# One of four partition copies of h2's first half moves from ScalarE to VectorE

### Which function is being tuned?

```python
e = jnp.stack([tbl_0[ids[:, 0]], ..., tbl_38[ids[:, 38]]], axis=1)   # 2048 x 39 fields x 16
h = x = e
for i, S in enumerate([128, 128, 128]):
    Wr = Ws[i].reshape(39, h.shape[1], S)
    out = relu(einsum('bfd,bgd,fgs->bsd', x, h, Wr) + bs[i][None, :, None])
    if i != 2:
        h, direct = out[:, :64], out[:, 64:]
    else:
        direct = out
    outs.append(direct)
z = sum(concatenate(outs, axis=1), axis=-1)
h = maximum(concatenate([z, dense_ctx], axis=1) @ W_top1 + b_top1, 0)
y = maximum(h @ W_top2 + b_top2, 0) @ W_top3
```

### Which lines change?

VectorE copies the first quarter of h2's first half to the fourth quarter; ScalarE leaves out step 3. A semaphore tells VectorE's own products that its copy is there, and the counts of `out1` go from nine to eight in a tile.

```diff
+H2_FINISHES = FINISHES - 1
...
+        h2a_copied = sem("h2a_copied")
...
                     if layer and c0 in (0, X_SLOTS):
-                        finished = 2 * QUARTERS if c0 else QUARTERS
-                        dve.wait_ge(out0 if layer == 1 else out1, FINISHES * j + finished)
+                        if layer == 1:
+                            dve.wait_ge(out0, FINISHES * j + (2 * QUARTERS if c0 else QUARTERS))
+                        else:
+                            dve.wait_ge(out1, H2_FINISHES * j + (2 * QUARTERS if c0 else QUARTERS) - 1)
+                            if c0 == 0:
+                                dve.wait_ge(h2a_copied, j + 1)
...
+            def copy_h2a(j):
+
+                dve.wait_ge(out1, H2_FINISHES * j + 1)
+                h = h_bank[h_place(j, H2_A)]
+                nc.vector.tensor_copy(h[P - QUARTER:P, 0:COLS[j]], h[0:QUARTER, 0:COLS[j]]).then_inc(h2a_copied, 1)
...
                 if owed:
                     make_lo(dve, *owed)
+                copy_h2a(j)
                 owed = products(j, 2)
...
                 for step in range(FINISHES_AT_ONCE):
-                    finish(j, 1, step)
+                    if step != QUARTERS - 1:
+                        finish(j, 1, step)
```

More of the change, by code:

```diff
@@ L593, in sum_layers01 @@
                 dve.wait_ge(out0, FINISHES * (j + 1))
-                dve.wait_ge(out1, FINISHES * (j + 1))
+                dve.wait_ge(out1, H2_FINISHES * (j + 1))
                 sum_tile(direct01[:, j % 2, 0:COLS[j]], 0, j)
+            def copy_h2a(j):
+                dve.wait_ge(out1, H2_FINISHES * j + 1)
+                h = h_bank[h_place(j, H2_A)]
+                nc.vector.tensor_copy(h[P - QUARTER:P, 0:COLS[j]], h[0:QUARTER, 0:COLS[j]]).then_inc(h2a_copied, 1)
             dve.wait_ge(x_again_made, 1)
@@ L721, in _ @@
                 if j:
-                    pe.wait_ge(out1, FINISHES * j)
+                    pe.wait_ge(out1, H2_FINISHES * j)
                 else:
@@ L738, in _ @@
                 if j == LAST:
-                    pe.wait_ge(out1, FINISHES * TILES)
+                    pe.wait_ge(out1, H2_FINISHES * TILES)
                 contract(j, 2, acc2, between=(lambda: top_layer2(0)) if j == LAST else None)
```

### Where does the old version spend its time?

How to read it: one execution, slowest core, us unless ns; L and a number is a source line. 1 busy time by engine, 2 the same in 40 slices (tenths; PEclk the granted TensorE clock), 3 DMA queues, 4 the chain that set the end, 5 groups by cost and what they waited for, 6 DMA issues and landing times.

```text
span 368.3 us, 4948 instructions; the slowest of 8 cores (362.1 to 368.3 us)
## 1 busy us (share of the span) xinstructions
PE 320.2 (87%) x1201; PEld 214.8 (58%) x1201; DVE 283.9 (77%) x299; ACT 243.8 (66%) x368; POOL 259.6 (70%) x181
## 2 busy tenths in 40 slices
PE   0055099989999999999999999999999999799997
PEld 0043086756556655665566566656665666459686
DVE  1321199799799989998999899999989995985610
ACT  0520466974997499749975997599659965972911
POOL 4777038989799979997999798776856583754320
PEclk9995559999999999999999999999999999899997
DMA  7746289699679669945695839283922420000000
GB/s 200 198 92 124 80 195 223 111 186 190 103 189 210 117 142 198 216 83 135 140 193 82 181 75 205 47 189 74 214 40 78 85 58 2 0 1 3 0 0 2
DMA packets 22945, 42.89 MB, mean 116 GB/s; under 512 B 15445, under 2 KB 17710, under 8 KB 20818
## 3 DMA queue, kind: packets, MB, share of 16 engines
q1 hardware_dynamic: 17590, 38.29, 48.6%
q10 hardware_dynamic: 2767, 3.62, 3.4%
q0 software_dynamic: 2560, 0.66, 2.8%
HBM read 41.89 MB, written 0.97 MB: 116 GB/s over the span
## 4 chain that ended last, share of the span: by engine, by line
PE 68%; ACT 16%; issue 6%; another core or an unknown queue 3%; DMA 3%; DVE 2%; ACTq 1%; POOL 0%; DVEq 0%; POOLq 0%
PE bank L663 28%; PE bank L652 25%; PE bank L640 12%; ACT bank L783 9%; ACT z_hi_pool L762 5%; DMA embedding_rows<-in_tables,table_row 2%; DVE z_pool L572 2%; PE bank L699 2%; ACT w_hi L797 1%; PE bank L686 1%; DMA ids_and_starts<-in_ids_and_starts 1%; ACTq L396 1%; ACT direct L773 1%; ACT z_hi_own L762 1%
## 5 line engine op out<-in xcount | busy, mean ns | idle before, releaser
L372 POOL TENSOR_TENSOR z_lo_pool<-z_pool,z_hi_pool 128x1024 fp32r<-128x1024 f32 (+4 forms) x96 | 182.1, 1903 | 60.0 <-ACT z_hi_pool L762 51.2
L663 PE MATMUL bank<-z_full,w_full 128*128 128x512 f32 (+6 forms) x318 | 133.2, 555 | 0.0
L762 ACT ACTIVATE z_hi_pool<-z_pool 128x1024 fp32r<-128x1024 f32 (+4 forms) x98 | 82.6, 860 | 54.2 <-DVE z_pool L572 47.8
L783 ACT ACTIVATE bank<-bank,b 32x512 f32<-32x512 f32 (+1 forms) x144 | 85.9, 597 | 37.5 <-remote 18.8
L572 DVE TENSOR_TENSOR z_pool<-x_wide,bank 128x1024 f32<-128x1024 f32 (+2 forms) x90 | 83.7, 954 | 19.7 <-ACT bank L783 19.6
L409 POOL DMA_INDIRECT embedding_rows<-in_tables,table_row x80 | 76.9, 961 | 30.1 <-DVE z_lo_pool L372 14.3
L663 PEld LDWEIGHTS bank<-z_full,w_full 128*128 128x128 f32 (+3 forms) x318 | 60.6, 193 | 45.2 <-issue 40.3
L652 PE MATMUL bank<-z_hi_pool,w_hi 128*128 128x512 f32 (+5 forms) x169 | 72.1, 431 | 8.2 <-ACT z_hi_pool L762 7.6
L572 DVE TENSOR_TENSOR z_full<-x_wide,bank 128x1536 f32<-128x1536 f32 (+5 forms) x45 | 70.7, 1571 | 0.7 <-PE bank L663 0.7
L652 PE MATMUL bank<-z_hi_pool,w_lo 128*128 128x512 f32 (+5 forms) x169 | 62.7, 375 | 0.0
L640 PE MATMUL bank<-z_lo_pool,w_hi 128*128 128x512 f32 (+5 forms) x169 | 60.8, 428 | 0.3 <-POOL z_lo_pool L372 0.3
(11 more groups left out here) (38 smaller groups left out, 156.2 us busy)
## 6 DMA issues: line engine op xcount, KB each, us to landing
x_wide<-x_rows SPq DMA_DIRECT2D x28, 640.0 KB
x_pairs<-x_rows SPq DMA_DIRECT2D x21, 390.0 KB
x_pairs<-x_rows SPq DMA_DIRECT2D x21, 156.0 KB
top<-in_W ACTq DMA_DIRECT2D x2, 1280.0 KB
x_base<-x_rows SPq DMA_DIRECT2D x21, 78.0 KB
embedding_rows<-in_tables,table_row POOLq DMA_INDIRECT x80
x_wide<-x_rows SPq DMA_DIRECT2D x4, 320.0 KB
x_pairs<-x_rows SPq DMA_DIRECT2D x6, 195.0 KB
```

What stands on the lines that cost most here:

```text
L372: eng.tensor_tensor(lo[r], z_of(kind, n)[r, m, cols], hi[r].bitcast(F32), ALU.subtract).then_inc(lo_made[kind], 1)
L663: ins = nc.tensor.matmul(acc[:, cols], w_of, z_full[r, n % FULL_RING, c - c0, cols], start=(c == 0), stop=(final and c == c1 - 1))
L762: nc.scalar.activation(z_hi[kind][r, n % HI_RING[kind], m, 0:COLS[j]], z_of(kind, n)[r, m, 0:COLS[j]], ACT.Copy).then_inc(hi_made[kind], 1)
L783: nc.scalar.activation(h[q * QUARTER:(q + 1) * QUARTER, cols], acc[src, cols], ACT.Relu, bias=bias[src, :]).then_inc(done, 1)
```

### What were the times without the change?

| what | before |
|---|---|
| time, median of 3 runs (lowest to highest) | 370.95 us (370.28 to 374.43) |
| the profiled execution: its time | 369.83 us |
| its span, slowest core (all cores) | 368.3 us (362.1 to 368.3) |
| TensorE matmul busy | 320.2 us, 87% |
| VectorE busy | 283.9 us, 77% |
| ScalarE busy | 243.8 us, 66% |
| GpSimd busy | 259.6 us, 70% |
| copies of ScalarE, line 783 | 144, together 85.9 us; one of 512 columns 0.64 us |
| share of the chain that ended last: TensorE, ScalarE, VectorE | 68%, 16%, 2% |

### What was predicted before the run?

TensorE was taken to bound the stretch, but for a gap at layer 2's start. Seven full tiles saving 3.5 to 4.6 us, the last perhaps 0.4 and the first nothing gave 366.8 us, range 365.2 to 370.2.

### What happened to the run time?

Change in run time: -1.4%.

The changed kernel took 365.86 us (median of 6 runs, 365.74 to 367.04). Its ratio to the kernel before is 0.9855, 95% interval 0.9822 to 0.9888: 1.1 to 1.8% faster. A second measurement of the same code on another chip gave 365.98 us and 0.9845 (0.9815 to 0.9875). The comparisons leave out runs that a disturbed die made longer.

A forecast was written before the change was run, and what follows sets the result against it.

The forecast's parts named there:

- The main cause: Before layer 2: ScalarE's last of four copies, 0.66 us, leaves the chain to product and rounding; all that follows comes 0.67 us earlier.
- TensorE's gap of 0.65 us in a tile: Where layer 2 begins, TensorE's next matmul could start at 169.65 but starts at 170.30 us; nearly all of this closes.
- VectorE's first product would come 0.67 us earlier: Layer 2's first product starts near 166.25 instead of 166.93 us, VectorE's copy ending near 166.1 as ScalarE's third copy does.
- a copy of 512 columns costs VectorE about 0.70 us: VectorE's copy, fitted into its 1.55 us idle time before the product, costs about as much as the 0.70 us product.
- seven tiles give 0.5 to 0.65 us each: The seven tiles of 512 columns together save 3.5 to 4.6 us.
- the first tile gives nothing: The first tile waits for weights and data, so the change saves nothing there.
- the way in which the whole change might fail: VectorE's copy starts late or, sharing a bank with ScalarE's writes, takes about 1.4 us; time stays at 371 us.
- the last tile gives perhaps 0.4 us: The last tile, half as wide as the others, saves perhaps 0.4 us.

### Why was the prediction right, and where a term was off?

The prediction gave 366.8 us in a range of 365.2 to 370.2; the kernel took 365.86 us, 1.45% (1.1 to 1.8%) less than before.

The main cause is the one it named: the fourth of four copies in a row left the chain from layer 1's end, over VectorE's first product of layer 2 and ScalarE's rounding of it, to TensorE's matmuls, and the wait at the end of that chain nearly closed. Two runs show it. With the loads of both engines unchanged, but ScalarE's copies reordered so that VectorE's product again waits for four of its operations, the kernel took 372.27 us, 0.6% more than before (0.2 to 0.9%). With a copy of nearly the same length (0.61 us) put back on ScalarE where it idles, it took 366.94 us, and a tile 35.9 us as in the changed kernel.

- That TensorE's gap of 0.65 us in a tile, where layer 2 begins, would nearly close: right. It is 0.05 us now, and a tile of 512 columns takes 35.87 instead of 36.47 us.
- That VectorE's first product would come 0.67 us earlier, its copy ending just as ScalarE's third does: 0.60 us. In the tile followed, VectorE's sums hold its copy until 163.18, so it ends at 163.88, and the product waits 0.21 us on it. Leaving the copy out made tiles 0.06 us shorter, so its lateness is worth no more than that.
- That a copy of 512 columns costs VectorE about 0.70 us, although ScalarE writes the same bank: right, 0.702 us, while ScalarE's copies stayed at 0.64 us. The Trainium skill, PSUM — Partial Sum Buffer, section "PSUM bank collisions raise a hardware error", says that two engines may use one bank at a time where they touch different quadrants of 32 partitions. The trace agrees, as nothing grew longer: VectorE reads partitions 0 to 31 and writes 96 to 127 from 163.18 to 163.88, while ScalarE's third copy writes partitions 64 to 95 of that bank; with the copies reordered, so that ScalarE writes another bank meanwhile, VectorE's copy took 0.702 us too. The Trainium skill, VectorE: DVE Perf Modes, section "Why PSUM operands drop a tier", holds float32 copies with an operand in PSUM to one element a cycle; at the 0.96 GHz that the page gives, 256 columns more cost 0.27 us by estimate. The trace agrees: the copies of 256 and 512 columns took 0.435 and 0.702 us, 0.267 us apart.
- That seven tiles give 0.5 to 0.65 us each: six did 0.49 to 0.60 us. One (tile 4 to 5) gave only 0.28 us; the cause is open. That stretch was 0.3 us longer than its neighbours without VectorE's copy and with the reordered copies too, but not with a copy added on ScalarE.
- That the first tile gives nothing: this term was wrong. From tile 0's first copy of h2 to tile 1's it costs 0.45 us. VectorE comes late there and has no idle time to hide its copy in: on one core the copy runs from 61.68 to 62.11, right behind other work, and the product starts at 62.29. With the copy left out, this stretch is 0.72 us shorter. The prediction had the mechanism, VectorE starting late, only as the way in which the whole change might fail.
- That the last tile gives perhaps 0.4 us: about right. TensorE waited 0.47 us ahead of the last layer 2 before (on ScalarE, behind its last h2 operation); the changed kernel has no such wait in its list of waits.
- What the sum lacked is TensorE's granted clock in two places. One is tile 7, whose next tile is half as wide, so TensorE has less to do while it waits: before the change it idled 1.79 and 1.05 us there, after it 1.19 and 1.05 us, and where the granted clock then fell to half, it stayed there for about 3 us. Before, tile 7 to 8 took 30.5 to 31.4 us on seven cores of eight and 29.0 us on the one that kept the clock; after, 28.4 us on six and 29.9 and 31.2 us on two. At the full clock the change is worth 0.59 us there, and on a core where the drop goes some 1.5 us more. The other is the end of the program. From tile 8's first copy of h2 to the last instruction, four cores of the kernel before took 29.5 to 29.7 us, at a mean granted clock of 0.60 to 0.62 over their last 11 us; seven cores of the changed kernel took 26.9 to 27.9 us at 0.76 to 0.86. With the reordered copies, which undo the gain, only one core of eight took over 29 us there, so no run ties this drop to the chain.

The sum by these terms, at the full clock: 0.45 - 3.12 - 0.59 = -3.26 us for the tiles, and -0.47 us for the last layer 2, so 3.7 us. The measured 1.1 to 1.8% are 4.1 to 6.6 us of 370.95. The rest, 0.4 to 2.9 us, is of the size of the 1.5 us or so by which the clock drop in tile 7 lengthened most cores before, and of the 2 us or so at the end of the program on half of them. How it divides between the two is not shown: the kernel with tile 7 alone put back ran from 366.91 to 390.4 us. So the number came out as near as it did partly by luck: the 0.45 us that the first tile costs was missing on one side of the sum, and what the clock gave back on the other.

### What carries over to other kernels?

Where several operations of one engine stand in a row ahead of a wait that binds, give one of them to an engine that idles at that moment: the gain is what the row gets shorter (here 0.60 us in a tile), not the load taken off, up to the idle time of the engine that waits at its end. Look at every tile, the first and last ones too, for whether the helper is idle there; where it is not, the copy stands in the chain in full (here 0.72 us in the first tile). A copy added to ScalarE, 65% busy, made the tile no longer in one place and 0.7 us longer in another, so its place is to be chosen by what runs just in time behind it.

### What did the runs show of the hardware that was not expected?

- The granted clock of TensorE has two levels in these traces, 1.00 and 0.50. Where layer 2 of tile 7 begins, TensorE idled twice. With 1.8 to 1.9 and then up to 1.05 us (the kernel before, the one with four copies in tile 7 alone and the one with ScalarE's copies reordered) the clock fell on 20 of 24 cores, and the step of a 512 column matmul went from 0.23 to 0.42 us for some 3 us. With 1.1 to 1.2 us in place of the first (the changed kernel in two traces, without VectorE's copy, and with a copy added where ScalarE idles) it fell on 7 of 32. With a copy added among ScalarE's roundings the idle times were 1.19 and 1.05 us too, and it fell on 7 of 8 cores, so the idle time just before does not decide it alone. The Trainium skill, TensorE: Matmul & The Clock Gate, Part 1, states two levels, 1.2 and 2.4 GHz. The windows view of core 0 of the changed kernel, one of the two on which the clock fell, agrees with a granted clock of 0.50 (start and end, length, busy time and count of PE, PEld, DVE, ACT and POOL, granted clock, DMA share, GB/s):

```profile
311.00:314.00 3.00, 2.70 (x6) 1.83 (x7) 2.97 (x4) 2.90 (x5) 2.65 (x2) 0.50 0.00 0
314.00:317.00 3.00, 3.00 (x8) 2.00 (x7) 2.90 (x4) 2.88 (x6) 2.07 (x1) 0.50 0.00 0
```

- One copy of 0.68 us a tile placed among ScalarE's roundings brought the changed kernel from 365.86 to 373.0 us, more than the whole change had given.
